# Decoder layer: gates moved into the block inverse, GpSimd reduced to copies, gaps reordered, no filler products

## What was changed

The gates enter the inverse: VectorE turns them once (`bg_t`), multiplies the turned blocks with them and puts them on the diagonal of the start matrix, so that the inverse comes out gated. u and w then need no multiplication, and ScalarE copies them out of PSUM. GpSimd only copies diagonal blocks; its wide multiplications (normalized keys, second memory's queries, keys and columns) go to VectorE. The clamp of the squared norms goes from VectorE to ScalarE. The scans of unit u2 move into gaps 5 and 7 of the period before, the decay projection of the second memory comes ahead of the keys, the order of the gaps is new, and the filler products are gone. In the experts, tile i+3 is transposed where tile i+2 was.

```diff
-SCAN, CENTRED, SCALE, KEYS, YMEAN, YVAR, XMEAN, XVAR, WO, P0 = range(200, 210)
-FILL = [(SCAN, CENTRED), (YMEAN,), (SCALE, P0), (KEYS, YVAR, P0 + 1),
-        (XMEAN, 0, 1, 2), (3, 4, 5), (XVAR, 6, 7, 8), (9, 10), (11, 12),
-        (13, 14, 15), (WO,), (P0 + 2,), (P0 + 3,), (P0 + 4, P0 + 5),
-        (P0 + 6,), (P0 + 7,), (P0 + 8,), (), ()]
-
-STEPS = {9: 0, 10: 3, 11: 6, 12: 9, 13: 11, 14: 14, 15: 17, 16: 20, 17: 23, 18: 26}
-IN_GAPS = {0: 4}
-BEFORE_JOIN = 8
+SCAN, KEYS, KEYS_R, COLS, YMEAN, YVAR, XMEAN, XVAR, WO, P0 = range(200, 210)
+FILL = [(P0, KEYS), (P0 + 1, YMEAN, KEYS_R), (P0 + 2, COLS), (P0 + 3, YVAR),
+        (XMEAN, 0, 1), (2, 3, SCAN), (4, 5, 6), (7, 8, SCAN), (9, 10, XVAR),
+        (11, 12), (13, 14, 15), (), (WO,), (P0 + 4,),
+        (), (P0 + 5,), (P0 + 6, P0 + 7), (P0 + 8,), ()]
+
+STEPS = {11: 0, 12: 4, 13: 8, 14: 12, 15: 15, 16: 18, 17: 21, 18: 25}
...
-                    bk = bank(u, g, free[g], after("x_ready", u, 1), after("off", u, 4))
+                    bk = bank(u, g, free[g], after("x_ready", u, 1))
...
-            def warm(n):
-
-
-
-                for _ in range(n):
-                    pe.matmul(ps_pred[:, 0, 0:2, :].rearrange("p j t -> p (j t)"), mean_w[:, :], wq[:, 0, 0:2 * C],
-                              start=True, stop=True)
-
...
-                warm(BEFORE_JOIN)
-                join(u1, h1, join_free, (lambda g: s1_q(u2, h2, g)) if u2 is not None else (lambda g: None))
+                if u2 is not None:
+                    s1_q(u2, h2, 0)
+                join(u1, h1, join_free, lambda g: s1_q(u2, h2, 1) if g == 0 and u2 is not None else None)
...
+                for g in range(2):
+                    act.wait_ge(*after("s1_full", u, 7 + g))
+                    act.activation(ksq[:, g, :], pj[g][:, :], ACT.Relu, bias=n2_less[:, 0:1]).then_inc(S["n2_clamped"], 1)
                 act.wait_ge(*after("n2_clamped", u, 2))
-                act.activation(ksq[:, :, :], ksq[:, :, :], ACT.Ln, scale=2.0 ** 40).then_inc(S["rkn_ln"], 1)
+                act.activation(ksq[:, :, :], ksq[:, :, :], ACT.Ln, scale=2.0 ** 40, bias=n2_least[:, 0:1]
+                               ).then_inc(S["rkn_ln"], 1)
...
+            def s2_u(u, h, c):
+                act.wait_ge(*after("u_full", u, c + 1))
+                act.activation(u_sb[:, :, :], ps_uw[:, 0, :, :], ACT.Copy).then_inc(S["u_ready"], 1)
+
+            def s2_w(u, h, c):
+                act.wait_ge(*after("w_full", u, c + 1))
+                act.activation(w_sb[:, :, :], ps_uw[:, 1, :, :], ACT.Copy).then_inc(S["w_ready"], 1)
...
+            def s1_kn(u, h):
+                dve.wait_ge(*after("rkn_ready", u, 1))
+                dve.wait_ge(*after("k_copied", u, 2))
+                a = flat(kn[:, :, :, 1:SEG])
+                dve.tensor_tensor(a, a, ksq[:, :, :].rearrange("p g (jc t) -> p (g jc) t", t=C), ALU.mult).then_inc(S["kn_ready"], 1)
+
+            def s1_queries(u, h):
+
+                dve.wait_ge(*after("q_copied", u, 4))
+                dve.wait_ge(*after("l_ready", u, 3))
+                for slot, by, done in ((QR_S, KR_S, "qrs_ready"), (QR_R, KR_R, "qrr_ready")):
+                    q = flat(big[h][:, slot, :, :, 1:SEG])
+                    dve.tensor_tensor(q, q, flat(big[h][:, by, :, :, 1:SEG]), ALU.mult).then_inc(S[done], 1)
...
+            def s1_keys_r(u, h):
+                dve.wait_ge(*after("qrr_ready", u, 1))
+                a = flat(big[h][:, KR_R, :, :, 1:SEG])
+                dve.tensor_tensor(a, a, flat(kn[:, :, :, 1:SEG]), ALU.mult).then_inc(S["krr_ready"], 1)
+
+            def s1_cols(u, h):
+                for s in range(2):
+                    dve.wait_ge(*after("kc_exp", u, s + 1))
+                    a = flat(kc[:, s, :, :, 1:SEG])
+                    dve.tensor_tensor(a, a, flat(kn[:, :, :, 1:SEG]), ALU.mult).then_inc(S[("kc_ready", "kc2_ready")[s]], 1)
...
                     dve.sem_clear(inv)
+                    dve.wait_ge(*after("bg_ready", u, 1))
+                    dve.transpose(bg_t[:, :], bg[h][:, :, :, :].rearrange("p n c j -> p (n c j)")).then_inc(inv, 1)
                     dve.wait_ge(*after("blk_ready", u, 1))
                     dve.memset(XB[:, :, :], 0.0).then_inc(inv, 1)
-                    dve.wait_ge(inv, 1)
-                    dve.memset(XB[:, :, :].rearrange("p t c -> p (t c)")[:, 0:HALF * HALF:HALF + 1], 1.0).then_inc(inv, 1)
+                    dve.wait_ge(inv, 2)
+                    dve.tensor_tensor(NB[:, :, :], NB[:, :, :], bg_t[:, :].unsqueeze(2).to_broadcast([P, HALF, HALF]),
+                                      ALU.mult).then_inc(inv, 1)
+                    dve.tensor_copy(XB[:, :, :].rearrange("p t c -> p (t c)")[:, 0:HALF * HALF:HALF + 1], bg_t[:, :]
+                                    ).then_inc(inv, 1)
...
-            def s2_scaled(u, h, c, n, dst):
-
-                dve.wait_ge(*after(("u_full", "w_full")[n], u, c + 1))
-                if c == 0 and n == 0:
-                    dve.wait_ge(*after("bg_ready", u, 1))
-                dve.tensor_tensor(dst[:, :, :], ps_uw[:, n, :, :], bg[h][:, c, n, :].unsqueeze(2).to_broadcast([P, JU, C]),
-                                  ALU.mult).then_inc(S[("u_ready", "w_ready")[n]], 1)
...
                 if u2 is not None:
-                    s1_scan(u2, h2, 0)
+                    s1_kn(u2, h2)
+                    s1_queries(u2, h2)
+                if next_b is not None and h0 == 1:
+                    ln1_scale(next_b, u2)
...
-                        pool.tensor_tensor(dv[rows(q), s, cs, :, :],
-                                           G[h][rows(q), s, cs, :, half * HALF:half * HALF + HALF],
-                                           bg[h][rows(q), cs, s, :].unsqueeze(3).to_broadcast([HALF, n, JU, HALF]), ALU.mult
-                                           ).then_inc(S["diag"], 1)
-                for s in range(2):
-                    for q in (0, 2):
-                        a = G[h][rows(q), s, :, :, HALF:C]
-                        pool.tensor_tensor(a, a, bg[h][rows(q), :, s, :].unsqueeze(3).to_broadcast([HALF, NC, JU, HALF]),
-                                           ALU.mult).then_inc(S["off"], 1)
-                pool.wait_ge(*after("off", u, 4))
+                        rows, half = slice(HALF * q, HALF * q + HALF), q % 2
+                        pool.tensor_copy(dv[rows, s, cs, :, :], G[h][rows, s, cs, :, half * HALF:half * HALF + HALF]
+                                         ).then_inc(S["diag"], 1)
...
-                if i + 2 < NX:
-                    x_turn(i + 2)
+                if i + 3 < NX:
+                    x_turn(i + 3)
...
-                if i + 2 < NX:
-                    x_copy(i + 2)
+                if i + 3 < NX:
+                    x_copy(i + 3)
```

More of the change, by code:

```diff
@@ L109, in delta_stage @@
         l_end = [sb(f"l_end{h}", [P, 2, JU, NC]) for h in range(2)]
-        bg = [sb(f"bg{h}", [P, NC, 2, JU]) for h in range(2)]
-        bg_ln = sb("bg_ln", [P, NC, 2, JU])
+        bg = [sb(f"bg{h}", [P, 2, NC, JU]) for h in range(2)]
+        bg_ln = sb("bg_ln", [P, 2, NC, JU])
+        bg_t = sb("bg_t", [P, HALF])
         kn = sb("kn", [P, JU, NC, SEG])
@@ L519, in _ @@
                 s1_project(1, 1, 0, n, [after("g_masked", 0, 3 * NC), after("kcn_ready", 0, 2 * NC),
-                                        after("a_exp", 1, 2), after("a_exp", 1, 4)])
+                                        after("a_exp", 1, 6), after("a_exp", 1, 8)])
             ln1_mean(1, after("rs1_ln", 0, 1))
             ln1_var(1)
-            join(0, 0, [after("bg_exp", 1, 8), after("a_exp", 1, 8)], lambda g: s1_q(1, 1, g))
+            s1_q(1, 1, 0)
+            join(0, 0, [after("bg_exp", 1, 8), after("n2_clamped", 1, 2)], lambda g: s1_q(1, 1, 1) if g == 0 else None)
             unit_period(0, 0, 0, 1, 1, 2, 0, 1, 1, None)
@@ L629, in s1_project @@
                 kind, g = n // 2, n % 2
-                if kind == 0:
-                    s1_decay(u, h, 0, g)
-                elif kind == 1:
+                if kind < 2:
+                    s1_decay(u, h, kind, g)
+                elif kind == 2:
                     s1_k(u, h, g)
-                elif kind == 2 and g == 1:
+                elif kind == 3 and g == 1:
                     s1_rkn(u, h)
-                elif kind == 3:
-                    s1_decay(u, h, 1, g)
                 elif kind == 4 and g == 0:
@@ L662, in s1_q @@
                 act.wait_ge(*after("s1_full", u, 10 + g))
-                for slot in (QR_S, QR_R):
+                for slot in (QR_R, QR_S):
                     act.activation(big[h][:, slot, 2 * g:2 * g + 2, :, 1:SEG],
@@ L676, in s1_v, with join @@
                 act.activation(v[:, c, :, :], ps_out[:, 1, :, :], ACT.Copy).then_inc(S["v_copied"], 1)
-            def join(u, h):
+            def join(u, h, between):
                 gm = G[h][:, :, :, :, :].rearrange("p s c j w -> p (s c j) w")
@@ L737, in unit_period @@
                 s1_v(u1, h1, NC - 1)
-                join(u1, h1)
```

(49 more changed lines are left out.)

120 lines of the change are left out of this document (42 added, 78 removed).

## What the kernel has to compute

```python
def step(carry, inp):                       # scan over the 256 positions, 16 heads of 64
    S, R = carry
    q_t, k_t, v_t, a_t, aR_t, b_t, g_t = inp
    kn = k_t / jnp.maximum(jnp.linalg.norm(k_t, axis=-1, keepdims=True), 1e-12)
    pred = jnp.einsum('bhji,bhj->bhi', S, kn)
    r = jnp.clip(v_t - pred, -CLIP, CLIP)
    S = a_t[..., None] * S
    kp = jnp.einsum('bhd,bhde->bhe', kn, S)
    S = S + b_t[..., None, None] * kn[..., None] * (v_t - kp)[..., None, :]
    o = jnp.einsum('bhji,bhj->bhi', S, q_t)
    R = aR_t[..., None] * R
    kpR = jnp.einsum('bhd,bhde->bhe', kn, R)
    R = R + g_t[..., None, None] * kn[..., None] * (r - kpR)[..., None, :]
    o = o + jnp.einsum('bhji,bhj->bhi', R, q_t)
    return ((S, R), o)
...
for e in range(E):
    y = y + _mlp(xt, w1[e], w2[e], w3[e]) * combine[:, e:e + 1]
```

## Where the time went without the edit

| | before |
|---|---|
| profiled execution, device time | 4821.49 us |
| its span | 4819.6 us |
| PE (TensorE) busy | 4162.0 us, 86% |
| DVE (VectorE) busy | 2875.1 us, 60% |
| ACT (ScalarE) busy | 1599.2 us, 33% |
| POOL (GpSimd) busy | 944.8 us, 20% |
| mean granted TensorE clock | 0.921 of full speed |
| first GpSimd multiply of a unit, two units running | starts at 984.18 and 1076.39 us |
| PE waiting for u_sb (L902) at L379, 400 to 2400 us | 100.4 us in 42 waits |

### One profiled run, no edit

How to read it: one execution, slowest core, us unless ns; L and a number is a source line. 1 busy time by engine, 2 the same in 40 slices (tenths; PEclk the granted TensorE clock), 3 DMA queues, 4 the chain that set the end, 5 groups by cost and what they waited for, 6 DMA issues and landing times. The chain is left out here.

```text
span 4819.6 us, 122932 instructions
## 1 busy us (share of the span) xinstructions
PE 4162.0 (86%) x50886; PEld 3203.3 (66%) x50886; DVE 2875.1 (60%) x6309; ACT 1599.2 (33%) x3747; POOL 944.8 (20%) x1049
## 2 busy tenths in 40 slices
PE   5888888888888888888888887699999998888886
PEld 3777777777777777777777776566666666455553
DVE  4777776776777777778767777255445452321124
ACT  3323332332333233233323322155555553111114
POOL 2222223222222322322232232000000000500004
PEclk8899899999999988999898998799999997999998
DMA  1000000000000000000000000300000003211113
GB/s 60 4 9 2 9 8 2 8 2 9 8 2 9 9 2 9 9 2 9 8 2 9 2 7 6 126 13 23 17 17 20 17 17 153 81 40 38 40 41 99
DMA packets 71482, 114.16 MB, mean 24 GB/s; under 512 B 7552, under 2 KB 59392, under 8 KB 68992
## 3 DMA queue, kind: packets, MB, share of 16 engines
q1 hardware_dynamic: 64896, 90.39, 5.5%
q0 software_dynamic: 6144, 16.79, 1.1%
HBM read 67.57 MB, written 39.58 MB: 22 GB/s over the span
## 5 line engine op out<-in xcount | busy, mean ns | idle before, releaser
L1083 POOL TENSOR_TENSOR XB<-gram,bg 32x128 f32<-32x128 f32 (+1 forms) x640 | 338.8, 529 | 568.3 <-DVE gram L849 416.2
L876 DVE TENSOR_TENSOR tmp<-NB,XB 128x31 f32<-128x31 f32 (+15 forms) x992 | 415.8, 419 | 25.5
L879 DVE TENSOR_TENSOR XB<-XB,tmp 128x31 f32<-128x31 f32 (+15 forms) x992 | 341.3, 344 | 34.0
L1378 ACT ACTIVATE x_sc<-x_sc,x_mx 128x256 f32<-128x256 f32 x512 | 253.7, 497 | 277.5 <-DVE x_mx L1446 277.5
L1446 DVE CUSTOM_DVE_ANT_0 x_sc<-x_ps_s,x_am 128x256 f32<-128x256 f32 x512 | 186.5, 421 | 266.4 <-PE x_ps_s L1291 266.4
L1059 POOL TENSOR_TENSOR big<-big 128x1024 f32<-128x1024 f32 x32 | 76.1, 2377 | 1048.8 <-ACT big L650 1008.7
L403 PE MATMUL ps_out<-big,st 64*64 64x64 f32 x1536 | 251.8, 261 | 32.7 <-issue 32.7
L405 PE MATMUL ps_out<-gram,u_sb 64*64 64x64 f32 x2048 | 268.9, 234 | 0.0
L406 PE MATMUL ps_out<-gram,w_sb 64*64 64x64 f32 x2048 | 268.1, 233 | 0.0
L300 PE MATMUL pj<-big,kc 64*64 64x192 f32 x2048 | 217.3, 349 | 47.3 <-DVE big L843 42.6
L1993 DVE COPY f_xtok<-f_ps_o 128x256 f32<-128x256 f32 x71 | 30.2, 425 | 380.6 <-PE f_ps_o L1746 380.6
(11 more groups left out here) (256 smaller groups left out, 10576.6 us busy)
## 6 DMA issues: line engine op xcount, KB each, us to landing
xd_scratch<-x_zeros SPq DMA_DIRECT2D x1, 9088.0 KB, 39.4
f_xtok<-xd_scratch SPq DMA_DIRECT2D x71, 128.0 KB, 2.1
yd_scratch<-f_xtok SPq DMA_DIRECT2D x71, 128.0 KB, 1.7
xin<-in_xT SPq DMA_DIRECT2D x16, 256.0 KB, 3.2
y<-in_xT SPq DMA_DIRECT2D x16, 256.0 KB, 3.0
x_scratch<-x SPq DMA_DIRECT2D x16, 256.0 KB, 3.0
x_x<-x_scratch SPq DMA_DIRECT2D x16, 256.0 KB, 3.1
x_cx<-in_ctxT SPq DMA_DIRECT2D x16, 256.0 KB, 3.1
```

The lines of the kernel that those rows point to most:

```text
L876: dve.tensor_tensor(t, NB[:, s + 1:HALF, s:s + 1].to_broadcast([P, n, m]), XB[:, s:s + 1, 0:m].to_broadcast([P, n, m]), ALU.mult).then_inc ...
L879: dve.tensor_tensor(XB[:, s + 1:HALF, 0:m], XB[:, s + 1:HALF, 0:m], t, ALU.subtract).then_inc(inv, 1)
L1083: pool.tensor_tensor(dv[rows(q), s, cs, :, :], G[h][rows(q), s, cs, :, half * HALF:half * HALF + HALF], bg[h][rows(q), cs, s, :].unsqueeze ...
L1378: act.activation(sc[:, h % SB, qt, :], sc[:, h % SB, qt, :], ACT.Exp, scale=-1.0, bias=mx[:, h % SB, qt:qt + 1], accum_out=sums[:, h % SB, ...
```

## A guess before measuring

The prediction took a loop through TensorE and VectorE to bound the first stage, neither engine alone. -5.5 us a unit over 32 units (-176 us) and -25 us in the experts took 4817 to 4616 us, stated as 4620, range 4530 to 4730.

## Measured

Run time went down by 5.7%.

The changed kernel takes 4540.81 us (median of four runs, 4536.06 to 4544.35) where the kernel before, run beside it, takes 4814.82 us. The ratio is 0.943, with a 95% interval of 0.9414 to 0.9446: 274 us less, or 5.7%.

The account below looks back on a forecast made before the run.

Parts of the forecast that it names:

- The wide multiplications cost 4.8 us a unit on VectorE and save it 6 us of delay: First stage, VectorE: four wide multiplies of 1.2 us added per unit, 6 us of delay beside GpSimd's multiplications removed.
- VectorE's net: First stage, VectorE: about -5 us a unit, nearly all in the inversion or just ahead of the Grams.
- Eight gate multiplications leave VectorE, and gated results no longer queue behind the inversion: First stage: VectorE loses eight multiplications of about 0.4 us a unit; less queueing saves perhaps 2 us of TensorE's waits.
- The clamps of the squared norms: First stage, VectorE: two clamps of 0.7 us per unit leave it, part of the 4.8 us lost.
- Two scans in the Gram stretch and a late inversion cost 1.5 us: First stage: inversion starts two gaps later, two scans enter a stretch with TensorE 97% busy; +1.5 us a unit.
- Fillers stand where TensorE waits anyway: First gap of a unit, TensorE: the four fillers take 2.07 us, but only where TensorE waits anyway.
- The rival: First stage: without fillers clock falls from 0.91 by a tenth, scans precede masks; +3 us a unit, 4890 us; slower: 0.09.
- 0.35 us a tile, 25 us, in the experts: Experts: turning tiles one step earlier removes a 0.60 us wait, copy maybe partly exposed; 0.35 x 71 = 25 us.

## Afterwards

### Why the time fell, and where the prediction was right and wrong

The prediction was 4620 us (4530 to 4730); measured were 4540.81 us, a fall of 274 us where 201 had been summed (176 in the first stage, 25 in the experts). The direction was right and the range held, though the time lies only 11 us above its lower end. The terms of the sum did less well: the gain from the wide multiplications was put far too low, that from the gates too high, the scans had the wrong sign, and the experts stood at little more than a third of what they gave. In the first stage these misses nearly cancel, so that its total (5.5 us a unit foretold, 6.55 measured) came out closer than its parts; that is in part luck.

**The main cause.** GpSimd's wide multiplications (four of 128x1024 a unit) held VectorE up when the two ran together, and VectorE sits on the loop that each unit of the first stage goes through. The change moved them to VectorE. With those four multiplications put back on GpSimd alone, the changed kernel took 4737.1 us, +196 us, against the stage's whole gain of 209.6 us. With four multiplications that nobody uses added on GpSimd instead, it took 4793.6 us, and VectorE's busy time for the same instructions rose by 261 us. In the kernel before, moving only these multiplications to VectorE gave 70 us. The single effects do not add up: each undone alone, the multiplications, the copies of u and w and the early scans give back 196, 83 and 29 us, 308 together, more than the stage gained. That each loss hides a part of the others would explain it, but no run undoes two parts at once. How the two thirds that the multiplications don't bring alone divide among the other parts in the old order was not measured, nor how much of each effect comes by way of TensorE's granted clock, which fell from 0.935 to 0.908 with the idle multiplications and rose from 0.921 to 0.938 when only the multiplications moved.

The trace agrees with the Trainium skill, SBUF — State Buffer, section "Who interferes with whom": "A DVE instruction with two SBUF inputs contends with a GpSimd instruction that reads SBUF". Its rule that the later one blocks until the earlier is through fits an elimination step of 0.42 us (a VectorE instruction with both inputs in SBUF) that started 0.38 us behind a GpSimd multiplication of 2.56 us, took 2.45 us and ended 0.27 us after it.

**"The wide multiplications cost 4.8 us a unit on VectorE and save it 6 us of delay": right in busy time, far too low in their effect.** The prediction put VectorE's net at about -5 us a unit in all, and its busy time fell by 171.2 us, 5.4 us a unit, with the delay by GpSimd as the largest term. By the kernel's own rows, 6.4 us were added (five multiplications of 1.22 us and small ones) and 4.8 us removed, so about 7 us of delay went (5.4 + 6.4 - 4.8), where 6 us had been put. But this net was taken as time one to one, and so the wide multiplications came to little more than 1 us a unit (6 of delay less four of 1.2 us). Moved alone in the kernel before they gave 2.2 us a unit, and put back on GpSimd in the kernel after they cost 6.1 us. In the kernel after, 1.9 us of these lie in the inversion and 4.3 us in the rest of a unit.

**"Eight gate multiplications leave VectorE, and gated results no longer queue behind the inversion": right in mechanism, too large in size.** The first was put at about 3.4 us a unit (part of the 4.8), the second at 2 us of TensorE's waits, the multiplication of the blocks at 1.2 us against them, a net of 4.2 us. With only the copies of u and w back on VectorE, which undoes the first two, the kernel took 4623.9 us, 2.6 us a unit more; TensorE's listed waits for u and w were 4.0 us a unit there and 0.7 us in the kernel after. With the gates back where they were altogether it took 4584.6 us, 1.4 us a unit more. The clamps of the squared norms, 1.4 us a unit in the prediction, were not undone by any run.

**"Two scans in the Gram stretch and a late inversion cost 1.5 us": wrong in sign for the scans.** With both scans put behind the inverse, where the kernel before had one of them, the changed kernel took 4569.9 us, 29 us more (0.9 us a unit). The Gram stretch did grow, from 26 to 27.5 us, but behind the inverse the scans hold up the next batch's layer norm: TensorE's projection waited 69.6 us for it there between 400 and 2400 us, against 11.2 us. The later start of the inversion cost nothing visible: from the blocks' turn to the finished inverse took 30.4 us instead of 39.5, and the rest of a unit grew only by 2.8. About 2.3 us of those 9.1 are GpSimd's delay (37.2 us with only the wide multiplications moved); moving the gates is none of it (30.4 us with the gates back). For the remaining 6.8 us no run names the cause: the clamps left, the start moved by two gaps, and VectorE's idle time in a unit's inversion fell from 7.3 to 2.4 us.

**"Fillers stand where TensorE waits anyway": right within the uncertainty.** With them back the kernel took 4525.2 us, 16 us less, with intervals that overlap. The rival, that the clock falls by a tenth without them and costs 3 us a unit, did not come: the mean granted clock was 0.921 before and 0.935 after. But a small part of it is there, as with the fillers back the clock was 0.948. TensorE idles 3.98 us ahead of a unit's first product; over this product and the projection behind it the granted clock was 0.50 (1.2 GHz), and that projection took 3.78 us instead of 1.99; with fillers in front it took 3.09 us. In the kernel before the clock fell as well, behind 2.94 us without a product: the first product and the fillers ran at 0.50 and 0.51, and the product behind them at 1.00. The fillers took the slow stretch there that a projection takes now. The Trainium skill, TensorE: Matmul & The Clock Gate, section "What's actually happening", calls the slow level the default, which activity releases; the trace agrees: TensorE works without a pause from 912.38 us on, at 0.50 until 918.18 us, at a mean of 0.91 until 920.34 us and at 1.00 behind it.

**"0.35 us a tile, 25 us, in the experts": wrong in size, and the largest miss in a stage's total.** The loop became 68.3 us shorter, 0.96 us a tile. It took 485.3 us before, and 485.0 us with only the wide multiplications of the first stage moved, but 417.0 us after and at most 417.9 us with any part of the first stage undone, so the earlier turn is the cause. The prediction took the 0.60 us wait in front of one up product, and cut it for a copy that might stay exposed. Neither held: in steady tiles the wait was 0.71 us, the end of the turn itself was exposed in front of it, and the copy vanished whole. From the turn's start to the product's start took 1.10 us before and takes 0.22 us now, and the product that had followed the wait is 0.1 us shorter (1.98 to 1.88 us): 0.98 us a tile, close to the 0.96 measured. Turning a tile one step earlier removes both halves of the hand-over, from TensorE to VectorE and back.

### What to carry to other kernels

- Price a GpSimd operation by what it does to VectorE at that moment, not by its own time: compare the same VectorE shape with and without GpSimd running (3.38 against 1.23 us here). If VectorE is on the critical loop, its own 1.22 us may be cheaper than GpSimd's 2.3 to 3.4 us beside it, even where its busy time says that the move is almost a wash: here that estimate gave 1 us a unit, and the runs 2.2 and 6.1.
- For a product that waits for another engine's copy of an earlier product, count from the start of the earlier product to the start of the later one, not the idle time alone: the wait shown was 0.6 to 0.7 us, the hand-over 1.1 us.
- A rearrangement that costs its engine something (the gates in the inverse, about 1.5 us a unit) can pay by letting another engine do the step that follows.

### What the runs showed of the hardware that was not expected

- 128 idle GpSimd multiplications of 128x1024, 3.0 us each, took 261 us of VectorE's time: 2.0 us of VectorE lost for each, two thirds of its length.
- GpSimd is slowed too. With its four multiplications put back in the new order, the one beside VectorE's small steps took 2.27 us on average and the three beside its wide ones 3.39, 2.97 and 2.90 us. One of these started 0.04 us behind a VectorE multiplication of 1.23 us and took 3.40 us, 1.13 more than 2.27.
- Even a TENSOR_SCALAR of 128x256 with one input in SBUF was caught: 2.27 us at its longest in the kernel before, and 0.30 us at its longest once only the wide multiplications had left GpSimd.
- A copy of 128x256 out of PSUM took ScalarE 0.38 us and VectorE 0.42 us, nearly the same; what the move to ScalarE gained was VectorE's time and its queue.
